# A mixture-of-experts block on TensorE: the second layer follows the first at distance 2 instead of 3, and ScalarE and VectorE exchange two kinds of rounding

## The chip, the cores and the metric

One core of a Trainium2 chip. The metric is the device time of one execution in microseconds; the time before is the median of three runs, and a profiled execution of the same kernel gives the rows below.

## The reference

The input x is (2, 1024, 256): two batches, 1024 tokens, 256 channels. A gate picks two of four experts for each batch. Then, for each batch:

```python
for e in range(E):
    h = gelu(x @ ew1[e] + eb1[e])        # 256 -> 1024
    y = h @ ew2[e] + eb2[e]              # 1024 -> 256
    out = out + w_be[:, e] * mask[e] * y
x = x + out + gelu(x @ sw1 + sb1) @ sw2 + sb2
w = scale * weight * cond; w = w * rsqrt(sum(w * w) + 1e-8)
x = x + einsum('boi,bil->bol', w, x.reshape(b, 256, 1024))
```

The mask takes a third of the tokens away from experts 1 and 2. The last line reshapes (it does not transpose) x before it multiplies.

## The kernel before

**Exactness.** Every product of fp32 matrices is made of three matmuls on operands rounded to fp32r (`hi`) and their remainders (`lo`): hi·hi, hi·lo and lo·hi (function `product`). So each tensor that is multiplied needs a rounding (a copy into fp32r) and a subtraction: x, the weights w1 and w2 of each load, and the hidden activations h.

**Steps and blocks.** Work is cut into 12 steps of 8 blocks, 96 in all. A step is half a batch (512 columns) under one set of weights: steps 0 to 3 are the shared expert (load 0), then two steps for each of the loads 1 to 4 (two experts for batch 0, two for batch 1). A block is one of the eight 128-row pieces of the hidden layer. `first(n)` makes its six matmuls into one of four PSUM banks `hid`; ScalarE evaluates gelu into `gelu` (ring of 3); then h_hi and h_lo are made (rings of 4); `second(n, c)` for c = 0, 1 makes six matmuls into the banks `mlp`, accumulated over the eight blocks of a step. Under an expert with a mask the matmuls take 344 columns instead of 512 (`window`; here load 3, steps 8 and 9).

**TensorE's order.** It is fixed by `LAG`: for each n it runs `first(n)` and then `second(n - LAG)`. The first `LAG` blocks have no second layer beside them; block 0 is `first_of_all`, the rest of them `first_low_last`, which puts off the two matmuls that need w1_lo to the end of the block. `first` in other blocks waits for the whole weights before it starts. In the last step the second layer runs with h as the stationary operand (`second_last`, 12 matmuls of 256 columns a block); its remaining `LAG` blocks and block 95 come behind the last `first`, and then the last products of the conv (`conv(2)`, `mix_last`).

**The other engines** are queues in the order of the blocks, with side work written in by hand (tables `after`, `HIGH_FROM`, `BIAS_FROM`). ScalarE in block n: gelu, then for some n a quarter of a weight matrix rounded (`high_weights`), biases, roundings of x or of the conv's rows. In the first blocks it also rounds the shared weights: `high_w2(0)` behind block 0, `high_w1(3)` behind block 1, `high_w2(3)` behind block 5. VectorE in block n: the cast h_hi (L780), the subtraction h_lo (L782), for j = LAG - 1 and LAG the adding of the step before to `acc` (`add_step`, L699), then side work: token sums, gate, `low_w2(0)` behind block 0, `low_w2(3)` behind block 7 (L711), `low_rows` (L665), and the weights' remainders (`low_weights`, L733 and L735). In the last step both engines scale h by the gate's weight as they split it (L506, L742).

**GpSimd** computes the gate's small numbers and then, at about 64 us, four 128x512 products for the norm of the conv's weights (L433, L436).

**DMA.** SP loads the weights of load n + 1 into `w1_raw`, `w2_raw` when the remainders of load n are made (`w1_ready`, `w2_ready`).

`second` of step 0 waits for its weights piece by piece, in the pieces (0, 2), (2, 4), (4, 6), (6, 8) of the eight blocks:

```python
if t == 0 and c == 0:
    pe.wait_ge(sw2_ready[CHUNK2_OF[j]], 1)
...
pe.wait_ge(h_ready, n + 1)
```

Of the kernel before, what the change touches and what calls it, by code (L numbers as in the profile page):

```python
# [9 lines left out]
ACT = mybir.ActivationFunctionType  # L10
# [15 lines left out]
HC = H // P  # L26
# [44 lines left out]

H_RING, HID_RING, G_RING = 4, 4, 3
WARM_UPS = 8
LAG = 3


W1_CHUNKS = [(0, 1), (1, 2), (2, 4), (4, 6), (6, 8)]
# [20 lines left out]
def build(nc, xt, w1s, w1e, w2s, w2e, b1e, small, mod_it, mod_oi, cond_rep, squares, out):  # L98
    with ExitStack() as ctx:
# [168 lines left out]
        def hid_bank(n):  # L268
            return hid[n % (HID_RING if n < HC * T_LAST else 2)]
# [172 lines left out]
        @block.scalar  # L442
        def _(act):
            act.dma_start(w1_raw[:, 0:1], w1s[:, 0:1]).then_inc(sw1_landed[0], 16)
            act.dma_start(sm[:], small).then_inc(small_landed, 16)
            act.wait_ge(warm_ready, 1)
            nc.scalar.activation(table_warm[:], warm[:, 0:1], ACT.Gelu_apprx_tanh)

            def high_x0(c):
                act.wait_ge(x0_landed[c], 16)  # L450
                nc.scalar.activation(x_hi[:, 0, c], acc[:, 0, c], ACT.Copy).then_inc(x0_hi_ready[c], 1)

            def high_x(grp):
                act.wait_ge(x_landed[grp], 16)
                for c in range(DC):
                    nc.scalar.activation(x_hi[:, grp, c], acc[:, grp, c], ACT.Copy).then_inc(x_hi_ready[grp], 1)

            def high_w1(k):
                a, z = W1_CHUNKS[k]
                act.wait_ge(sw1_landed[k], 16)  # L460
                nc.scalar.activation(w1_hi[:, 0, a:z], w1_raw[:, a:z], ACT.Copy).then_inc(sw1_hi_ready[k], 1)

            def high_w2(k):
                a, z = W2_CHUNKS[k]
                act.wait_ge(sw2_landed[min(k, 1)], 16)
                nc.scalar.activation(w2_hi[:, 0, a:z], w2_raw[:, a:z], ACT.Copy).then_inc(sw2_hi_ready[k], 1)

            def high_rows(k):
                act.wait_ge(turn_landed, 16 * QUARTERS * (TURN_OF_PART[k] + 1))
                for c in range(IC):  # L470
                    nc.scalar.activation(quarters(rows_hi, c), by_quarter(rows, c), ACT.Copy).then_inc(rows_hi_ready, 1)

            def add_biases(b, j):
                if j == 0:
                    act.wait_ge(bias_ready, DC)
                    act.wait_ge(acc_ready, DC * 2 * (b + 1))
                parts = [(h, c, *piece) for h in range(2) for c in range(DC) for piece in pieces(h)]
                for h, c, s, r, rs, i0, i1 in parts[j * len(parts) // HC:(j + 1) * len(parts) // HC]:
                    to = cols(acc, 2 * b + h, c, r, rs, i0, i1)
                    last = nc.scalar.activation(to, to, ACT.Identity, bias=bias[:, c, b, s:s + 1])  # L480
                if j == HC - 1:
                    last.then_inc(biases_added, 1)

            def high_weights(n, j):
                u = n % 2
                q = slice(j % 4 * HC // 4, (j % 4 + 1) * HC // 4)
                if j < 4:
                    if j == 0:
                        act.wait_ge(w1_landed, 16 * n)
                        if n in LAST_STEP_OF_BUFFER:  # L490
                            act.wait_ge(hidden_ready, HC * LAST_STEP_OF_BUFFER[n])
                    last = nc.scalar.activation(w1_hi[:, u, q], w1_raw[:, q], ACT.Copy)  # L492
                else:
                    if j == 4:
                        act.wait_ge(w2_landed, 16 * n)
                        if n in LAST_STEP_OF_BUFFER:
                            act.wait_ge(h_used, HC * LAST_STEP_OF_BUFFER[n])
                    last = nc.scalar.activation(w2_hi[:, u, q], w2_raw[:, q], ACT.Copy)
                last.then_inc(w_hi_ready, 1)

            def scale_high(n):
                act.wait_ge(gelu_ready, n + 1)
                act.wait_ge(h_used, n - H_RING + 1)
                for s, _, _, i0, i1 in pieces(1):
                    k = (SLOTS - 1) * SEG + s
                    last = nc.scalar.activation(of_block(h_hi[:, n % H_RING], i0, i1), of_block(gelu[:, n % G_RING], i0, i1),  # L506
                                                ACT.Copy, scale=coef[:, B - 1, k:k + 1])
                last.then_inc(h_scaled, 1)

            high_w1(0)  # L510
            high_x0(1)
            high_w1(1)
            high_w1(2)

            after = {(0, 0): [(high_w2, 0)], (0, 1): [(high_w1, 3)], (0, 2): [(high_w1, 4), (high_w2, 1)],
                     (0, 3): [(high_w2, 2)], (0, 4): [(high_x, 1)], (0, 5): [(high_w2, 3)],
                     (1, 0): [(high_x, 2)], (1, 3): [(high_x, 3)],
                     (8, 2): [(high_rows, 0)], (10, 3): [(high_rows, 1)], (11, 7): [(high_rows, 2)]}

            for t, (u, h) in enumerate(STEPS):  # L520
                load, b = UNITS[u]
                for j in range(HC):
                    n = HC * t + j
                    act.wait_ge(hidden_ready, n + 1)
                    if n >= G_RING:
                        act.wait_ge(h_ready, n - G_RING + 1)
                    if n == 0:
                        act.wait_ge(small_landed, 16)
                    if j == 0 and load:
                        act.wait_ge(b1_landed, 16 * load)  # L530
                    by = b1[:, load, j:j + 1] if load else of_small("sb1")[:, j:j + 1]
                    nc.scalar.activation(gelu[:, n % G_RING], hid_bank(n)[:], ACT.Gelu_apprx_tanh,  # L532
                                         bias=by).then_inc(gelu_ready, 1)
                    if t == T_LAST:
                        scale_high(n)
                    for load_n, chunk in HIGH_FROM.items():
                        if chunk <= n < chunk + HC:
                            high_weights(load_n, n - chunk)
                    for batch, block_from in BIAS_FROM.items():
                        if block_from <= n < block_from + HC:  # L540
                            add_biases(batch, n - block_from)
                    for what, arg in after.get((t, j), []):
                        what(arg)
            for r in range(RH):
                for c in range(IC):
                    act.wait_ge(last_rows_added, IC * r + c + 1)
                    nc.scalar.activation(last_hi[:, c, last_cols(r)], last_sum[:, c, last_cols(r)], ACT.Copy).then_inc(last_hi_ready, 1)
            act.wait_ge(y_ready, DC * (len(PARTS) + RH))
            r, oc = LAST_BY_ACT
            act.dma_start(out[B - 1, oc, :, (RH + r) * D:(RH + r + 1) * D],  # L550
                          acc[:, GROUPS - 1, oc, last_cols(r)]).then_inc(stored, 16)

        @block.vector
        def _(dve):
# [169 lines left out]
            def high_x0(c):  # L724
                dve.wait_ge(x0_landed[c], 16)
                v.tensor_copy(x_hi[:, 0, c], acc[:, 0, c]).then_inc(x0_hi_ready[c], 1)

            def low_weights(n, j):
                u = n % 2
                q = slice(j % 4 * HC // 4, (j % 4 + 1) * HC // 4)  # L730
                dve.wait_ge(w_hi_ready, HC * (n - 1) + j + 1)
                if j < 4:
                    v.tensor_tensor(w1_lo[:, u, q], w1_raw[:, q], w1_hi[:, u, q], ALU.subtract).then_inc(w1_ready, 1)  # L733
                else:
                    v.tensor_tensor(w2_lo[:, u, q], w2_raw[:, q], w2_hi[:, u, q], ALU.subtract).then_inc(w2_ready, 1)  # L735
# [35 lines left out]
            for t in range(len(STEPS)):  # L771
                for j in range(HC):
# [3 lines left out]
                    else:  # L776
                        if n >= H_RING:
                            dve.wait_ge(h_used, n - H_RING + 1)
                        dve.wait_ge(gelu_ready, n + 1)
                        v.tensor_copy(h_hi[:, n % H_RING], gelu[:, n % G_RING]).then_inc(h_hi_ready, 1)  # L780
                        dve.wait_ge(h_hi_ready, n + 1)
                        v.tensor_tensor(h_lo[:, n % H_RING], gelu[:, n % G_RING], h_hi[:, n % H_RING],  # L782
                                        ALU.subtract).then_inc(h_ready, 1)
                    if t > 0 and j in (LAG - 1, LAG):
# [2 lines left out]
                        what(*of)  # L787
                    for load_n, block_from in HIGH_FROM.items():
                        if block_from < n <= block_from + HC:
                            low_weights(load_n, n - block_from - 1)  # L790
            low_rows(2)
            dve.wait_ge(turn_landed, 16 * QUARTERS * len(TURNS))
# [273 lines left out]
```

## Time and profile before

| | us |
|---|---|
| median of 3 runs | 270.55 (270.48 to 270.58) |
| the profiled execution, its time | 270.89 |
| the profiled execution, its span | 269.1 |
| TensorE busy | 265.2 |
| VectorE busy | 190.6 |
| ScalarE busy | 115.0 |
| GpSimd busy | 23.1 |

The span runs from the first to the last instruction of the profiled execution; its time has launch and end around it. PE is TensorE's matmul, PEld its weight load (which runs beside the matmul ahead of it), DVE VectorE, ACT ScalarE, POOL GpSimd. Busy time counts each instruction from start to end once; a matmul's end is modelled, so the distance from start to start says more than its length.

### The profile page before, as it was taken

The page shows a single profiled execution, that of the slowest core. Times are in us where ns is not written, and L with a number is a line of the kernel's source. Part 1 is how long each engine was busy: PE and PEld are TensorE (multiplying, and loading weights), DVE is VectorE, ACT ScalarE, POOL GpSimd, SP SyncE. Part 2 cuts the span into 40 slices and gives each one's busy share as a digit, 9 for nine tenths or more (in the row PEclk, how much of TensorE's full clock was granted, in tenths as well). Part 3 has the DMA queues.
Part 4 walks back from the last instruction along what each step waited for, and adds up shares of the span by engine and source line. Part 5 has one row for each costly group of instructions (what it writes and reads, how often), then busy time and mean ns, then how long its engine had stood idle before and what let it go on. Part 6 is the DMA issues. An engine that isn't in the chain of part 4 may idle for free.

```text
span 269.1 us, 3805 instructions
## 1 busy us (share of the span) xinstructions
PE 265.2 (99%) x1276; PEld 227.3 (84%) x1276; DVE 190.6 (71%) x406; ACT 115.0 (43%) x212; POOL 23.1 (9%) x60
## 2 busy tenths in 40 slices
PE   8999999999999999999999999999999999999995
PEld 7888888888888888888888888889999988888995
DVE  4788888666997379856468658558989576539365
ACT  4673232222565655354544422247524331276650
POOL 3400000488300000000100000000000000000000
PEclk9999999999999999999999999999999999999999
DMA  6870000006113401240000431300020400140404
GB/s 210 254 284 0 1 0 2 0 1 262 51 22 136 156 4 47 113 159 0 4 2 0 160 118 44 136 25 0 2 80 40 121 2 4 79 158 0 158 4 156
DMA packets 8384, 20.17 MB, mean 75 GB/s; under 512 B 1568, under 2 KB 4384, under 8 KB 7328
## 3 DMA queue, kind: packets, MB, share of 16 engines
q1 hardware_dynamic: 7920, 19.42, 20.5%
q8 instruction: 23, 0.38, 0.6%
q10 hardware_dynamic: 432, 0.30, 0.3%
q14 instruction: 9, 0.07, 0.1%
HBM read 15.52 MB, written 4.19 MB: 73 GB/s over the span
## 4 chain that ended last, share of the span: by engine, by line
PE 99%; DVE 0%; issue 0%
PE mlp L822 16%; PE mlp L821 16%; PE mlp L820 16%; PE hid L821 16%; PE hid L822 16%; PE hid L820 16%; PE hid L817 1%; PE hid L928 0%; PE hid L932 0%; PE hid L929 0%; PE hid L919 0%; PE hid L912 0%; PE hid L914 0%; DVE acc L809 0%; PE hid L916 0%; PE hid L921 0%
## 5 line engine op out<-in xcount | busy, mean ns | idle before, releaser
L532 ACT ACTIVATE gelu<-hid,b 128x512 f32<-128x512 f32 x64 | 44.1, 689 | 93.7 <-PE hid L822 93.6
L780 DVE CAST h_hi<-gelu 128x512 fp32r<-128x512 f32 x88 | 38.0, 432 | 54.2 <-ACT gelu L532 53.8
L821 PE MATMUL hid<-x_lo,w_hi 128*128 128x512 f32 (+1 forms) x186 | 70.3, 378 | 0.0
L820 PE MATMUL hid<-x_hi,w_hi 128*128 128x512 f32 (+1 forms) x186 | 70.3, 378 | 0.0
L822 PE MATMUL hid<-x_hi,w_lo 128*128 128x512 f32 (+1 forms) x186 | 70.3, 378 | 0.0
L822 PE MATMUL mlp<-h_hi,w_lo 128*128 128x512 f32 (+1 forms) x176 | 66.4, 377 | 0.0
L821 PE MATMUL mlp<-h_lo,w_hi 128*128 128x512 f32 (+1 forms) x176 | 66.4, 377 | 0.0
L820 PE MATMUL mlp<-h_hi,w_hi 128*128 128x512 f32 (+1 forms) x176 | 66.4, 377 | 0.0
L782 DVE TENSOR_TENSOR h_lo<-gelu,h_hi 128x512 fp32r<-128x512 f32 x88 | 64.2, 729 | 3.0
L820 PEld LDWEIGHTS hid<-x_hi,w_hi 128*128 128x128 f32 x186 | 34.9, 188 | 6.0
L822 PEld LDWEIGHTS hid<-x_hi,w_lo 128*128 128x128 f32 x186 | 34.9, 188 | 6.0
L821 PEld LDWEIGHTS hid<-x_lo,w_hi 128*128 128x128 f32 x186 | 34.9, 188 | 6.0
L532 ACT ACTIVATE gelu<-hid,sm 128x512 f32<-128x512 f32 x32 | 22.0, 688 | 41.4 <-PE hid L822 41.2
L821 PEld LDWEIGHTS mlp<-h_lo,w_hi 128*128 128x128 f32 x176 | 33.1, 188 | 5.7
L820 PEld LDWEIGHTS mlp<-h_hi,w_hi 128*128 128x128 f32 x176 | 33.0, 188 | 5.7
L822 PEld LDWEIGHTS mlp<-h_hi,w_lo 128*128 128x128 f32 x176 | 33.0, 188 | 5.6
L699 DVE SCALAR_TENSOR_TENSOR acc<-mlp,coef,acc 128x170 f32<-128x170 f32 (+2 forms) x58 | 15.9, 338 | 0.0
L742 DVE SCALAR_TENSOR_TENSOR h_lo<-gelu,coef,h_hi 128x170 fp32r<-128x170 f32 (+1 forms) x24 | 8.0, 390 | 10.1 <-ACT h_hi L506 10.1
L492 ACT ACTIVATE w_hi<-w_raw 128x512 fp32r<-128x512 f32 x16 | 10.0, 624 | 2.7 <-DMA w_raw<-in_w1e_dram 2.7
L733 DVE TENSOR_TENSOR w_lo<-w_raw,w_hi 128x512 fp32r<-128x512 f32 x16 | 10.9, 684 | 0.1
L480 ACT ACTIVATE acc<-acc,bias 128x170 f32<-128x170 f32 (+2 forms) x32 | 11.0, 392 | 0.0
L735 DVE TENSOR_TENSOR w_lo<-w_raw,w_hi 128x512 fp32r<-128x512 f32 x16 | 10.9, 684 | 0.0
(152 smaller groups left out, 207.3 us busy)
## 6 DMA issues: line engine op xcount, KB each, us to landing
w_raw<-in_w1e_dram SPq DMA_DIRECT2D x4, 1024.0 KB, 4.9
w_raw<-in_w2e_dram SPq DMA_DIRECT2D x4, 1024.0 KB, 4.8
squares_dram<-turned SPq DMA_DIRECT2D x4, 512.0 KB, 2.8
acc<-in_xt_dram SPq DMA_DIRECT2D x3, 512.0 KB, 7.5
rows<-squares_dram SPq DMA_DIRECT2D x12, 128.0 KB, 2.9
out_dram<-acc SPq DMA_DIRECT2D x6, 256.0 KB, 2.1
w_raw<-in_w1s_dram SPq DMA_DIRECT2D x3, 256.0 KB, 4.4
w_raw<-in_w2s_dram SPq DMA_DIRECT2D x1, 768.0 KB, 5.8
```

The source lines that it names most:

```text
L480: last = nc.scalar.activation(to, to, ACT.Identity, bias=bias[:, c, b, s:s + 1])
L492: last = nc.scalar.activation(w1_hi[:, u, q], w1_raw[:, q], ACT.Copy)
L532: nc.scalar.activation(gelu[:, n % G_RING], hid_bank(n)[:], ACT.Gelu_apprx_tanh, bias=by).then_inc(gelu_ready, 1)
L699: last = v.scalar_tensor_tensor(out=to, in0=of, scalar=coef[:, b, k:k + 1], in1=to, op0=ALU.mult, op1=ALU.add)
L733: v.tensor_tensor(w1_lo[:, u, q], w1_raw[:, q], w1_hi[:, u, q], ALU.subtract).then_inc(w1_ready, 1)
L735: v.tensor_tensor(w2_lo[:, u, q], w2_raw[:, q], w2_hi[:, u, q], ALU.subtract).then_inc(w2_ready, 1)
L742: last = v.scalar_tensor_tensor(out=of_block(h_lo[:, n % H_RING], i0, i1), in0=of_block(gelu[:, n % G_RING], i0, i1), scalar=coef[:, B - 1 ...
L780: v.tensor_copy(h_hi[:, n % H_RING], gelu[:, n % G_RING]).then_inc(h_hi_ready, 1)
L782: v.tensor_tensor(h_lo[:, n % H_RING], gelu[:, n % G_RING], h_hi[:, n % H_RING], ALU.subtract).then_inc(h_ready, 1)
L820: nc.tensor.matmul(to, s_hi, m_hi, start=first, stop=False)
L821: nc.tensor.matmul(to, s_hi, m_lo, start=False, stop=False)
L822: return nc.tensor.matmul(to, s_lo, m_hi, start=False, stop=final)
```

## The change

`LAG` goes from 3 to 2. In all steps but the last, ScalarE evaluates gelu twice from the same PSUM bank, first into `h_hi` (rounded as it is written), then into `gelu`; VectorE's cast L780 is gone, and it only subtracts. The rounding of the experts' weights (`high_weights`) moves from ScalarE, where it stood behind gelu of block n, to VectorE, one block later, right ahead of `low_weights`. The roundings of the shared weights and of x stay where they were.

```diff
-LAG = 3
+LAG = 2
...
-            def high_weights(n, j):
...
-                    last = nc.scalar.activation(w1_hi[:, u, q], w1_raw[:, q], ACT.Copy)
...
-                    last = nc.scalar.activation(w2_hi[:, u, q], w2_raw[:, q], ACT.Copy)
-                last.then_inc(w_hi_ready, 1)
...
+                    if t < T_LAST:
+                        if n >= H_RING:
+                            act.wait_ge(h_used, n - H_RING + 1)
+                        nc.scalar.activation(h_hi[:, n % H_RING], hid_bank(n)[:], ACT.Gelu_apprx_tanh,
+                                             bias=by).then_inc(h_hi_ready, 1)
                     nc.scalar.activation(gelu[:, n % G_RING], hid_bank(n)[:], ACT.Gelu_apprx_tanh,
                                          bias=by).then_inc(gelu_ready, 1)
                     if t == T_LAST:
                         scale_high(n)
-                    for load_n, chunk in HIGH_FROM.items():
-                        if chunk <= n < chunk + HC:
-                            high_weights(load_n, n - chunk)
...
+            def high_weights(n, j):
+                u = n % 2
+                q = slice(j % 4 * HC // 4, (j % 4 + 1) * HC // 4)
+                if j < 4:
+                    if j == 0:
+                        dve.wait_ge(w1_landed, 16 * n)
+                        if n in LAST_STEP_OF_BUFFER:
+                            dve.wait_ge(hidden_ready, HC * LAST_STEP_OF_BUFFER[n])
+                    last = v.tensor_copy(w1_hi[:, u, q], w1_raw[:, q])
+                else:
+                    if j == 4:
+                        dve.wait_ge(w2_landed, 16 * n)
+                        if n in LAST_STEP_OF_BUFFER:
+                            dve.wait_ge(h_used, HC * LAST_STEP_OF_BUFFER[n])
+                    last = v.tensor_copy(w2_hi[:, u, q], w2_raw[:, q])
+                last.then_inc(w_hi_ready, 1)
...
                         if n >= H_RING:
                             dve.wait_ge(h_used, n - H_RING + 1)
+                        dve.wait_ge(h_hi_ready, n + 1)
                         dve.wait_ge(gelu_ready, n + 1)
-                        v.tensor_copy(h_hi[:, n % H_RING], gelu[:, n % G_RING]).then_inc(h_hi_ready, 1)
-                        dve.wait_ge(h_hi_ready, n + 1)
                         v.tensor_tensor(h_lo[:, n % H_RING], gelu[:, n % G_RING], h_hi[:, n % H_RING],
                                         ALU.subtract).then_inc(h_ready, 1)
...
                         if block_from < n <= block_from + HC:
+                            high_weights(load_n, n - block_from - 1)
                             low_weights(load_n, n - block_from - 1)
```

## Rows read from the trace of the kernel before

**Rows 1.** The page: span and busy time of TensorE and VectorE

```profile
span 269.1 us, 3805 instructions
...
PE 265.2 (99%) x1276; PEld 227.3 (84%) x1276; DVE 190.6 (71%) x406; ACT 115.0 (43%) x212; POOL 23.1 (9%) x60
```

**Rows 2.** Waits: waiting engine, tile and line, releaser, us in total, times, longest

```profile
ACT gelu L532 <- PE hid L822: 134.8, 88, 4.8
...
PE hid L817 <- DVE warm L747: 1.0, 1, 1.0
```

**Rows 3.** Timeline of blocks 0 to 2: start, us, engine, line, operation, idle before

```profile
7.44 0.67 ACT L532 ACTIVATE gelu<-hid,sm 128x512 f32<-128x512 f32 x1
...
7.57 0.69 DVE L706 TENSOR_TENSOR w_lo<-w_raw,w_hi 128x512 fp32r<-128x512 f32 x1 [1.04 <-ACT w_hi L461]
...
8.01 0.62 ACT L466 ACTIVATE w_hi<-w_raw 128x512 fp32r<-128x512 f32 x1
8.20 0.19 PEld L928 LDWEIGHTS hid<-x_hi,w_hi 128*128 128x128 f32 x1
...
8.68 0.69 DVE L782 TENSOR_TENSOR h_lo<-gelu,h_hi 128x512 fp32r<-128x512 f32 x1
...
9.29 0.69 DVE L711 TENSOR_TENSOR w_lo<-w_raw,w_hi 128x512 fp32r<-128x512 f32 x1
...
9.56 0.19 PEld L820 LDWEIGHTS hid<-x_hi,w_hi 128*128 128x128 f32 x1
```

**Rows 4.** Timeline: VectorE in block 7, and the first weight load of S(6)

```profile
23.01 0.43 DVE L780 CAST h_hi<-gelu 128x512 fp32r<-128x512 f32 x1 [0.19 <-ACT gelu L532]
...
23.48 0.69 DVE L782 TENSOR_TENSOR h_lo<-gelu,h_hi 128x512 fp32r<-128x512 f32 x1
24.09 0.68 DVE L711 TENSOR_TENSOR w_lo<-w_raw,w_hi 128x512 fp32r<-128x512 f32 x1
...
27.24 0.19 PEld L820 LDWEIGHTS mlp<-h_hi,w_hi 128*128 128x128 f32 x1
```

**Rows 5.** Timeline around 64 us: VectorE's h_lo(22), GpSimd's products, ScalarE's wait

```profile
64.28 3.22 DVE L782 TENSOR_TENSOR h_lo<-gelu,h_hi 128x512 fp32r<-128x512 f32 x1
64.41 2.54 POOL L433 TENSOR_TENSOR mod_p<-mod_nat,cond_row 128x512 f32<-128x512 f32 x2
66.40 0.63 ACT L492 ACTIVATE w_hi<-w_raw 128x512 fp32r<-128x512 f32 x1 [2.69 <-DMA w_raw<-in_w1e_dram]
...
67.03 2.55 POOL L436 TENSOR_TENSOR mod_p<-mod_p 128x512 f32<-128x512 f32 x2
```

**Rows 6.** Timeline of step 8: VectorE in blocks 65, 66 and 70, loads of F(72), S(69)

```profile
180.47 0.69 DVE L782 TENSOR_TENSOR h_lo<-gelu,h_hi 128x512 fp32r<-128x512 f32 x1
...
182.83 0.69 DVE L782 TENSOR_TENSOR h_lo<-gelu,h_hi 128x512 fp32r<-128x512 f32 x1
183.44 1.00 DVE L699 SCALAR_TENSOR_TENSOR acc<-mlp,coef,acc 128x170 f32<-128x170 f32 x3
...
184.34 0.68 DVE L733 TENSOR_TENSOR w_lo<-w_raw,w_hi 128x512 fp32r<-128x512 f32 x1
...
192.21 0.19 PEld L820 LDWEIGHTS hid<-x_hi,w_hi 128*128 128x128 f32 x1
...
192.51 0.69 DVE L782 TENSOR_TENSOR h_lo<-gelu,h_hi 128x512 fp32r<-128x512 f32 x1
...
193.17 0.19 PEld L820 LDWEIGHTS mlp<-h_hi,w_hi 128*128 128x128 f32 x1
```

**Rows 7.** Timeline of the tail: S(92) to S(95), VectorE's scaling of h(95)

```profile
254.69 0.28 PE L820 MATMUL mlp<-w_hi,h_hi 128*128 128x256 f32 x1
...
256.74 1.01 DVE L742 SCALAR_TENSOR_TENSOR h_lo<-gelu,coef,h_hi 128x170 fp32r<-128x170 f32 x3 [1.81 <-ACT h_hi L506]
...
258.88 0.19 PEld L820 LDWEIGHTS mlp<-w_hi,h_hi 128*128 128x128 f32 x1
...
259.00 0.28 PE L820 MATMUL mlp<-w_hi,h_hi 128*128 128x256 f32 x1
```

More of the change, by code:

```diff
@@ L482, in add_biases @@
                     last.then_inc(biases_added, 1)
-            def high_weights(n, j):
[L485 to L491, printed above, removed]
-                    last = nc.scalar.activation(w1_hi[:, u, q], w1_raw[:, q], ACT.Copy)
[L493 to L497, printed above, removed]
-                    last = nc.scalar.activation(w2_hi[:, u, q], w2_raw[:, q], ACT.Copy)
-                last.then_inc(w_hi_ready, 1)
             def scale_high(n):
```

## The prediction, made before the change was run

> Blocks are named as in the code: F(n) is the first layer's six matmuls for block n (0 to 95), S(n) the second layer's. Times are of the profiled execution before.
>
> **What bounds the kernel now.** I read the page's busy times first. TensorE works for all but 3.9 us of the span, VectorE for 71% [rows 1]. Next the waits: TensorE's only long one is 1.0 us, ahead of its first matmul [rows 2]; the long waits are those of ScalarE for TensorE. So from about 7 us on TensorE never waits, and the end moves in two ways alone: other matmuls, or a new wait. The change leaves every matmul as it is. Work moved between ScalarE and VectorE saves nothing by itself; it matters where a wait of TensorE ends. A wait once opened is paid in full, since no later gap absorbs it. I therefore went through the timeline for how early each input of TensorE is, and kept the places where little is left.
>
> **The frame.** Six matmuls of 512 columns take 1.36 us (weight loads at 8.20 and 9.56) [rows 3], so a block of F and S takes 2.72. With distance 3 the order is F(n+3), S(n); with 2 it is F(n+2), S(n). One more S stands ahead of each F. Measured from F(n), the results of block n are wanted 2.72 us earlier. All margins shrink by that.
>
> **The new chain of a block.** Before: gelu, cast (0.47 from start to next start, 23.01 to 23.48), subtraction [rows 4]. After: two ACTIVATEs, the second starting 0.57 behind the first (two successive ScalarE starts, 7.44 and 8.01 [rows 3]), then the subtraction. It ends 0.10 to 0.11 later. VectorE is rid of 88 casts and takes over 32 of the same form: (88 - 32) x 0.43 = 24 us less busy, which buys nothing while TensorE doesn't wait. In a block with weights VectorE has the same work as before (one cast, two subtractions), the h subtraction now ahead of the cast. For a signal between engines I take 0.06, between 0 and the 0.08 by which GpSimd's second pair follows its first (66.95 to 67.03) [rows 5].
>
> **Start, F(2).** With distance 3, blocks 1 and 2 multiply w_lo last; with 2 only block 1 does, and F(2) waits for w_lo at its beginning. That subtraction ends at 7.57 + 0.69 = 8.26, its signal at 8.32; TensorE wants to load at 8.20 [rows 3]. **0.12**.
>
> **Start, S(0).** It now comes right behind F(2), wanted at 9.56 + 0.12 = 9.68. It needs h(0) and the second layer's first weights, and ScalarE rounds these behind both gelus: gelus from 7.44 and 8.01, rounding from 8.58, done 9.20. VectorE subtracts h from 8.78 (8.68 + 0.10), then w_lo from 8.78 + 0.61 = 9.39 (the pitch of two subtractions, 8.68 to 9.29) to 10.07, signal 10.13 [rows 3]. 10.13 - 9.68 = **0.45**.
>
> **Start, S(6).** It needs the last piece of the shared w2_lo, which VectorE makes behind h(7). Before, that ran 24.09 to 24.77 and S(6) loaded at 27.24: 2.5 us of margin. Now 24.77 + 0.11 + 0.06 = 24.94 against 27.24 - 2.72 = 24.52 [rows 4]. **0.42**.
>
> **The tail.** Behind F(95) stand three blocks of S before, two now. One costs (259.00 - 254.69) / 3 = 1.44. F(95), and with it ScalarE's and VectorE's scaling of h(95), come 1.44 later in TensorE's own order: 256.74 + 1.01 + 1.44 + 0.06 = 259.25, and the load is wanted at 258.88 [rows 7]. **0.37**. The row sums and the last conv follow from there; their stores only shift.
>
> **Step 8, where windows make a block shorter.** F and S take 0.96 each (192.21 to 193.17), and VectorE has the weights of load 4, the adding of step 7 and the low rows. The adding moves one block forward, into blocks 65 and 66. h_lo(65) starts at 180.47 + 0.11 = 180.58; the block's work (0.61, adding 0.90, cast 0.47, subtraction 0.61) lasts until 183.17, when h(66) is ready too. From h_lo(66) to h_lo(70) before took 192.51 - 182.83 = 9.68, with one adding (0.90) that is now earlier. h(70) is done at 183.17 + 8.78 + 0.69 + 0.06 = 192.70. In this frame S(70) loads where S(69) did, less 1.36 - 0.96: 193.17 - 0.40 = 192.77 [rows 6]. Margin 0.07: **0** in the sum, up to 0.3 in the range. This cover is used up; each 0.1 more on VectorE there would be a stall.
>
> **Around 64 us, GpSimd.** h_lo(22) took 3.22 us instead of 0.69, while GpSimd's first two products ran [rows 5]. It ended at 67.50; now, with GpSimd's chain and this one both about 0.1 later, at 67.6, signal 67.67. S(22) loads 16 blocks behind S(6): 27.24 + 16 x 2.72 = 70.76 before, now 68.04. Margin 0.37: **0**. VectorE also takes over the wait for the expert's weights that held ScalarE for 2.69 us until 66.40 [rows 5]. Behind it would queue h_lo(24), and TensorE behind that; but VectorE reaches it only behind h_lo(22) and h_lo(23), past 67.6, so it costs nothing.
>
> The rows show h_lo(22) held until the first pair of products was done (66.95), then finishing in 0.55. The Trainium skill says that VectorE with two SBUF inputs, or in a two-port mode as for a cast, and GpSimd take the shared port pair as an exclusive lock for a whole instruction ("SBUF — State Buffer", section "SBUF: two separate sides"). The trace agrees on the blocking (3.22 against 0.69). By that rule the weights' casts, new on VectorE, can be held too; it would be a loss where h_lo(22) is held for the second pair as well, which is rival A.
>
> **The sum.** 0.12 + 0.45 + 0.42 + 0.37 = 1.36 us. Against the profiled execution: span 269.1 to 270.5, its time 270.89 (1.8 around the span) to 272.25. The median of the runs, 0.34 under it, goes from 270.55 to 271.9. Signals at 0 to 0.08 give 1.12 to 1.44; with the 0.3 of step 8 the likeliest case reaches from 271.6 to 272.4.
>
> **Rivals.** What a run can tell from no change is about 0.2%, 0.54 us.
> A. GpSimd holds h_lo(22) through its second pair, until 67.03 + 2.55 + 0.10 = 69.68; it ends 70.23, signal 70.29, 2.25 past 68.04: 274.2. For it: the first pair let nothing in between. Against: VectorE got in at 66.95, between the pairs, as its end shows. 0.07.
> B. VectorE becomes the bound in step 8: if its pieces in blocks 66 to 70 cost 0.1 to 0.2 more each, S(70) is 0.4 to 0.9 late: 272.3 to 272.8. For it: the margin of 0.07 and no idle time. Against: the same instructions as before. 0.12.
> C. The start costs nothing, because the shared weights arrive in another order than I lay out; the tail's 0.37 is left: 270.9, no measurable change. Against: every time used there is a row. 0.12.
> D. Faster: the matmuls lose time to VectorE's traffic. Six of 512 columns take 1.36, 0.227 each, where 512 columns at 2.4 GHz are 0.213. Over some 1,200 matmuls 0.013 is 16 us; VectorE's work falls by 24 of 191 us. If the loss goes with it, an eighth, 2.0 us, comes back: 270.55 + 1.36 - 2.0 = 269.9. It decides from 0.0016 us a matmul ((1.36 + 0.54) / 1,200). For it: the windowed matmuls, beside a full VectorE, lose 0.96 / 6 - 344 / 2,400 = 0.017. Against: 16 blocks at different VectorE loads kept the pitch of 2.72, and I take the loss as fixed. 0.06.
> My forecast 0.63. Faster 0.06 (D), same 0.12 (C), slower 0.82. The range 270.9 to 273.0 takes in C, the forecast and B (0.87); it leaves out A and D.
>
> **What would show it.** In the waits of the changed kernel: TensorE for VectorE's w_lo of the second layer, twice (about 0.45 and 0.42, near 10 and 27 us), once at w_lo of the first layer (0.12), and once for h_lo in the last step (0.37); none at S(22), close to none at S(70). Matmul pitch 0.227 as now, granted clock as before. The prediction is wrong if TensorE's busy time changes by over 0.5 us, if a wait for h_lo of a microsecond or more stands near 70 us, or if the waits at the start are missing.

## The result and the profile after

The changed kernel takes 272.09 us (median of 5 runs, 271.54 to 272.46), the kernel before 270.55 beside it (270.36 to 270.93). The ratio is 1.0051, 95% interval 1.0040 to 1.0061: slower by 1.4 us by the ratio and 1.5 by the medians, where 1.36 was forecast. The profiled execution has a span of 270.6 us against 269.1.

The page of the changed kernel, which answers to [rows 1]: span, then busy times.

```profile
span 270.6 us, 3808 instructions
...
PE 266.3 (98%) x1276; PEld 226.9 (84%) x1276; DVE 165.4 (61%) x350; ACT 148.8 (55%) x268; POOL 20.2 (7%) x60
```

VectorE has 25 us less to do and ScalarE 34 more, and neither shows in the time. The waits are where the time is. These are all of TensorE's waits of the changed kernel for VectorE from the first blocks' `w_lo` on (engine, what waited, for what: us in total, times, longest), beside the one wait of [rows 2]; PEld, the weight load, is the instruction that waits; the 0.2 of PE for `w_lo` is a part of the longest of these waits.

```profile
PEld mlp L822 <- DVE w_lo L696: 1.1, 2, 0.6
PE hid L819 <- DVE warm L749: 1.0, 1, 1.0
...
PEld hid L822 <- DVE w_lo L691: 0.4, 1, 0.4
...
PEld mlp L822 <- DVE h_lo L744: 0.3, 1, 0.3
...
PE mlp L822 <- DVE w_lo L696: 0.2, 1, 0.2
```

L696 makes the shared w2_lo, L691 the shared w1_lo, L744 scales h in the last step. That is the list of the forecast: two waits for w2_lo, one for w1_lo, one for h_lo at the end. The timeline of the changed kernel at these places answers to [rows 3, 4, 7]:

```profile
7.84 0.69 DVE L691 TENSOR_TENSOR w_lo<-w_raw,w_hi 128x512 fp32r<-128x512 f32 x1 [1.15 <-ACT w_hi L461]
7.96 0.61 PE L934 MATMUL hid<-x_hi,w_lo 128*128 128x512 f32 x2
8.59 0.19 PEld L822 LDWEIGHTS hid<-x_hi,w_hi 128*128 128x128 f32 x1 [0.43 <-DVE w_lo L691]
...
9.71 0.68 DVE L696 TENSOR_TENSOR w_lo<-w_raw,w_hi 128x512 fp32r<-128x512 f32 x1
9.88 0.39 PE L824 MATMUL hid<-x_hi,w_lo 128*128 128x512 f32 x1
10.45 0.19 PEld L822 LDWEIGHTS mlp<-h_hi,w_hi 128*128 128x128 f32 x1 [0.62 <-DVE w_lo L696]
10.45 0.50 PE L822 MATMUL mlp<-h_hi,w_hi 128*128 128x512 f32 x1 [0.19 <-DVE w_lo L696]
10.79 0.40 PE L823 MATMUL mlp<-h_lo,w_hi 128*128 128x512 f32 x1
...
26.41 0.68 DVE L696 TENSOR_TENSOR w_lo<-w_raw,w_hi 128x512 fp32r<-128x512 f32 x1
26.70 0.39 PE L824 MATMUL hid<-x_hi,w_lo 128*128 128x512 f32 x1
27.15 0.19 PEld L822 LDWEIGHTS mlp<-h_hi,w_hi 128*128 128x128 f32 x1 [0.49 <-DVE w_lo L696]
...
259.32 1.01 DVE L744 SCALAR_TENSOR_TENSOR h_lo<-gelu,coef,h_hi 128x170 fp32r<-128x170 f32 x3 [1.81 <-ACT h_hi L489]
260.02 0.28 PE L824 MATMUL hid<-w_hi,h_lo 128*128 128x256 f32 x1
260.38 0.19 PEld L822 LDWEIGHTS mlp<-w_hi,h_hi 128*128 128x128 f32 x1 [0.29 <-DVE h_lo L744]
```

In each case the weight load starts 0.05 or 0.06 us behind the end of VectorE's instruction (8.53 to 8.59, 10.39 to 10.45, 27.09 to 27.15, 260.33 to 260.38), so VectorE's instruction is what it waited for.

Two sizes can be read. The load is late by its distance from the start of the matmul ahead of it, beside which it runs when nothing holds it: at S(0) 10.45 - 9.88 = 0.57. What TensorE loses is read from start to start: the matmuls at 9.88, 10.45 and 10.79 span 0.91 where two of 0.227 take 0.45, a loss of 0.46. In the same way for the others (at F(2) the matmul ahead is the second of the two at 7.96, which starts near 8.18):

| wait of TensorE | forecast | load late by | lost |
|---|---|---|---|
| F(2), for w1_lo | 0.12 | 0.41 | 0.29 |
| S(0), for w2_lo(0) | 0.45 | 0.57 | 0.46 |
| S(6), for w2_lo(3) | 0.42 | 0.45 | 0.33 |
| S(95), for h_lo(95) | 0.37 | 0.36 | 0.35 |
| sum | 1.36 | | 1.43 |

The span grew by 1.5.

Step 8, the changed kernel's VectorE in blocks 65, 66 and 70 and TensorE's load of S(70), which answer to [rows 6]:

```profile
183.16 0.69 DVE L783 TENSOR_TENSOR h_lo<-gelu,h_hi 128x512 fp32r<-128x512 f32 x1 [1.66 <-PE mlp L824]
...
185.74 0.69 DVE L783 TENSOR_TENSOR h_lo<-gelu,h_hi 128x512 fp32r<-128x512 f32 x1
...
194.51 0.68 DVE L783 TENSOR_TENSOR h_lo<-gelu,h_hi 128x512 fp32r<-128x512 f32 x1
...
195.28 0.19 PEld L822 LDWEIGHTS mlp<-h_hi,w_hi 128*128 128x128 f32 x1
```

h_lo(70) ends at 195.19, its signal is due at 195.25, and S(70) loads at 195.28, in its turn. From h_lo(66) to h_lo(70) it is 8.77 us; 8.78 was worked out.

### The profile page after: what moved, and what is told of

It is laid out like the page before. It is cut to its first block, busy times and chain, and to the rows that moved or that the text cites. A ratio compares the mean times of both kernels' runs of the same rounds, so it can differ in the third digit from the quotient of the medians.

```text
span 270.6 us, 3808 instructions
## 1 busy us (share of the span) xinstructions
PE 266.3 (98%) x1276; PEld 226.9 (84%) x1276; DVE 165.4 (61%) x350; ACT 148.8 (55%) x268; POOL 20.2 (7%) x60
## 4 chain that ended last, share of the span: by engine, by line
PE 93%; DMA 2%; DVE 2%; ACT 1%; issue 1%; SPq 0%; DVEq 0%
PE mlp L822 16%; PE mlp L823 16%; PE mlp L824 16%; PE hid L823 15%; PE hid L824 15%; PE hid L822 15%; DMA w_raw<-in_w1s_dram 2%; ACT gelu L520 1%; DVE h_lo L783 1%; DVE w_lo L696 0%; ACT h_hi L489 0%; DVE h_lo L744 0%; SPq L289 0%; ACT h_hi L518 0%; DVE acc L811 0%
## 5 line engine op out<-in xcount | busy, mean ns | idle before, releaser
L783 DVE TENSOR_TENSOR h_lo<-gelu,h_hi 128x512 fp32r<-128x512 f32 x88 | 62.0, 705 | 83.3 <-PE mlp L824 71.9
L518 ACT ACTIVATE h_hi<-hid,b 128x512 fp32r<-128x512 f32 x56 | 38.6, 690 | 65.1 <-PE hid L824 65.1
L822 PE MATMUL hid<-x_hi,w_hi 128*128 128x512 f32 (+1 forms) x188 | 71.2, 379 | 0.0
L823 PE MATMUL hid<-x_lo,w_hi 128*128 128x512 f32 (+1 forms) x188 | 71.1, 378 | 0.0
L824 PE MATMUL hid<-x_hi,w_lo 128*128 128x512 f32 (+1 forms) x188 | 71.1, 378 | 0.0
L518 ACT ACTIVATE h_hi<-hid,sm 128x512 fp32r<-128x512 f32 x32 | 22.0, 689 | 33.8 <-PE hid L824 33.8
L744 DVE SCALAR_TENSOR_TENSOR h_lo<-gelu,coef,h_hi 128x170 fp32r<-128x170 f32 (+1 forms) x24 | 8.1, 393 | 10.1 <-ACT h_hi L489 10.0
```

The lines of the kernel that those rows point to most:

```text
L518: nc.scalar.activation(h_hi[:, n % H_RING], hid_bank(n)[:], ACT.Gelu_apprx_tanh, bias=by).then_inc(h_hi_ready, 1)
L744: last = v.scalar_tensor_tensor(out=of_block(h_lo[:, n % H_RING], i0, i1), in0=of_block(gelu[:, n % G_RING], i0, i1), scalar=coef[:, B - 1 ...
L822: nc.tensor.matmul(to, s_hi, m_hi, start=first, stop=False)
L823: nc.tensor.matmul(to, s_hi, m_lo, start=False, stop=False)
L824: return nc.tensor.matmul(to, s_lo, m_hi, start=False, stop=final)
```

## The experiments

Each ran with the kernel before beside it on the same chip; ratios are to that kernel.

**swap_d3: the exchange without the shorter distance.**

```diff
-LAG = 2
+LAG = 3
```

> The changed kernel with the distance set back to 3: gelu evaluated twice and the experts' weights rounded on VectorE stay. My theory (all the loss is in four waits of TensorE that the shorter distance opens): w2_lo(0) is ready near 10.4 us and S(0) loads near 10.9, S(6) and the tail have 2.7 and 1.4 us more, so no wait of TensorE after its first microseconds: 270.6, within 0.2% of the kernel before, ratio 0.999 to 1.001. Rival (the exchange of work between ScalarE and VectorE costs, for example through the two gelus in a chain): about half of the loss or more stays, 271.3 or above.

Measured: 270.88 us, ratio 1.0007 (0.9999 to 1.0016). In its profile TensorE has no wait after its first block. Two gelus on ScalarE and the weights on VectorE cost nothing that can be told apart. The rival, half of the loss or more, falls.

**dist2_only: the distance without the exchange.** The edit is to the kernel before.

```diff
-LAG = 3
+LAG = 2
```

> The kernel before with distance 2 alone; casts on VectorE and weights on ScalarE as before. My theory: F(2) and S(0) together 0.47 (w2_lo(0) done 9.97 + 0.06 against 9.56), S(6) 24.77 + 0.06 - 24.52 = 0.31, tail 0.37: 1.15, 271.7, ratio 1.004. The second gelu adds only about 0.1 to each of two waits. Rival (the exchange is what costs): 270.6. Second rival (distance 2 needs the exchange, since VectorE's casts make it late in step 8 or around 64 us): waits for h_lo there, 272.5 or above.

Measured: 271.91 us, ratio 1.0043 (1.0030 to 1.0056). Its waits of TensorE are the same four:

```profile
PEld mlp L820 <- DVE w_lo L711: 0.8, 2, 0.5
...
PEld hid L820 <- DVE w_lo L706: 0.7, 1, 0.7
...
PEld mlp L820 <- DVE h_lo L742: 0.3, 1, 0.3
```

The shorter distance is the cause, with or without the exchange, and no wait for h_lo in step 8 or near 64 us stands among them.

**start3: distance 3 for the first eight blocks.**

```diff
+START_LAG = 3
...
-                elif n < LAG:
+                elif n < START_LAG:
                     first_low_last(n)
+                elif n <= HC:
+                    first(n)
+                    both_chunks(n - START_LAG, None)
+                    if n == HC:
+                        both_chunks(n - LAG, None)
```

> The changed kernel with distance 3 for the first eight blocks (blocks 1 and 2 with w_lo last, F(3) to F(8) with S three behind), then S(5) and S(6) both behind F(8), and distance 2 from there. My theory: the waits at F(2), S(0) and S(6), 0.29 + 0.45 + 0.33 = 1.07 in the trace of the changed kernel, vanish; the tail's 0.35 stays: 271.0 (270.8 to 271.3). Rival (a wait moved shows up later, or a steady cost per block): 271.7 or above.

Measured: 271.06 us, ratio 1.0013 (1.0004 to 1.0022). The three waits of the start are gone from its profile, the tail's is there. About 1 us of the loss is the start's.

**tail3: S(92) held back.**

```diff
-                    if n < HC * len(STEPS) - 1:
+                    if n < HC * len(STEPS) - 2:
...
-                for n in range(N_LAST - LAG, N_LAST):
+                for n in range(N_LAST - LAG - 1, N_LAST):
```

> The changed kernel with S(92) kept back behind F(95), so that three blocks of S cover the splitting of h(95). My theory: the wait of 0.35 before S(95) vanishes, nothing else moves: 0.35 below the changed kernel, 271.7; in the profile no wait of TensorE for h_lo in the last step. Rival (the wait only hides another one, such as the conv's rows): as the changed kernel, 272.1.

Measured: 272.01 us, ratio 1.0055 (1.0041 to 1.0068): no gain, against my expectation. The timeline of this run, where S(94) begins:

```profile
255.80 1.01 DVE L744 SCALAR_TENSOR_TENSOR h_lo<-gelu,coef,h_hi 128x170 fp32r<-128x170 f32 x3 [1.81 <-ACT h_hi L489]
...
256.87 0.39 PE L822 MATMUL mlp<-w_hi,h_hi 128*128 128x256 f32 x1 [0.17 <-DVE h_lo L744]
```

The edit brought F(95) forward, right behind F(94), so h(95) was early. But the blocks of S that stand behind the last F run in two halves, the first halves of all of them first. So only the first half of S(92), 0.72 us, was still between F(94) and S(94), where all of S(92) had been: now h_lo(94), done at 256.81, was late by 0.4. Moving cover from one block to the next moves the wait.

**last3: the whole last step at distance 3.**

```diff
-                    if n < HC * len(STEPS) - 1:
+                    if HC * T_LAST + LAG < n < HC * len(STEPS) - 1:
                         for r in range(RH):
-                            second_last(n - LAG, r)
+                            second_last(n - LAG - 1, r)
...
-                for n in range(N_LAST - LAG, N_LAST):
+                for n in range(N_LAST - LAG - 1, N_LAST):
```

> The changed kernel with distance 3 from block 91 on: the sharper form of the run that kept back one block only, where the wait for h_lo moved from S(95) to S(94) and stayed 0.4. My theory: with every S of the last step one block later the wait is gone: 0.35 below the changed kernel, 271.7. Rival (the last step's wait can't be removed, something else is due next): as the changed kernel, 272.1.

Measured: 271.88 us, ratio 1.0037 (1.0024 to 1.0051). Its profile has no wait in the last step, only those of the start. The ratio moved by 0.0014 (0.4 us) from the changed kernel's; the intervals overlap, so it is the trace that shows it.

**both_ends3: distance 3 at both ends, 2 between** (the edits of start3 and last3 together).

> The changed kernel with distance 3 for the first eight blocks and again from block 91 on (F(90) without an S behind it), distance 2 for the blocks between. My theory: no wait of TensorE is left after its first microseconds, so the whole loss is gone: 270.6, ratio 0.999 to 1.0015, although 80 blocks run at distance 2 with two gelus. Rival (a steady cost of distance 2 or of the exchange): 271.2 or above.

Measured: 270.87 us, ratio 1.0010 (1.0001 to 1.0019). All of TensorE's waits in its profile:

```profile
PE hid L820 <- DVE warm L750: 1.0, 1, 1.0
PEld hid L820 <- DVE warm L750: 1.0, 1, 1.0
PEld hid L917 <- DVE x_lo L704: 0.4, 1, 0.4
PEld hid L919 <- ACT x_hi L452: 0.4, 1, 0.4
...
PEld hid L924 <- DVE x_lo L704: 0.2, 1, 0.2
PEld hid L915 <- ACT w_hi L462: 0.2, 1, 0.2
```

They belong to the first block, as before the change. Distance 2 over some 80 blocks costs nothing that can be told from swap_d3 (1.0010 against 1.0007); the waits are at the ends alone. What stays open is the 0.2 to 0.3 us by which this run and swap_d3 lie above the kernel before. For swap_d3 the interval takes in 1, for this run it just doesn't; no wait shows it (the spans of the two profiled executions, 268.7 and 268.8, are below 269.1), and I can't say what it is.

**w2lo3_early: the last shared w2_lo one block sooner.**

```diff
-                     (0, 4): [(low_w2, 2)], (0, 5): [(low_x, 1)], (0, 7): [(low_w2, 3)],
-                     (0, 6): [(sum_tokens, 0)], ...
+                     (0, 4): [(low_w2, 2)], (0, 5): [(low_x, 1)],
+                     (0, 6): [(low_w2, 3), (sum_tokens, 0)], ...
```

> The changed kernel with the last piece of the shared w2_lo made behind block 6 instead of block 7. My theory: the wait of 0.33 at S(6) vanishes and nothing takes its place: 271.75. Rival: the wait at the start hides another (the token sums now end later, so h_lo(7) or x_lo is late): no gain, 272.1.

Measured: 271.71 us, ratio 1.0037 (1.0023 to 1.0051). The interval overlaps that of the changed kernel; the trace decides. One wait for w2_lo is left where there were two:

```profile
PEld mlp L822 <- DVE w_lo L696: 0.5, 1, 0.5
```

Nothing took its place. That wait was an order in VectorE's queue, not a lack of time.

**f2_low_last: block 2 multiplies w1_lo last.**

```diff
-                elif n < LAG:
+                elif n <= LAG:
                     first_low_last(n)
+                    if n == LAG:
+                        both_chunks(0, None)
```

> The changed kernel with block 2 also multiplying w_lo last, so that F(2) does not wait for it. My theory, read from the trace of the changed kernel: what sets S(0) is w2_lo(0), ready at 10.4 whatever TensorE does; F(2) without its wait of 0.29 only comes to S(0) sooner and waits there. The two terms are one of 0.6 to 0.75: no gain, 272.1. Rival (two independent waits, as the sum of the prediction treats them): 0.3 less, 271.8.

Measured: 272.06 us, ratio 1.0045 (1.0030 to 1.0059): no gain, as expected. By itself its trace doesn't decide. The wait at F(2) is gone and that at S(0) is 0.34, not the 0.7 I expected; but the same 0 and 0.33 stand in the profiles of tail3 and w2lo3_early, whose start is that of the changed kernel. What differs is when the weights land. ScalarE's rounding of the third piece of w1, which waits for its DMA, in the changed kernel and in tail3:

```profile
7.18 0.63 ACT L461 ACTIVATE w_hi<-w_raw 128x512 fp32r<-128x512 f32 x1 [1.24 <-DMA w_raw<-in_w1s_dram]
```

```profile
6.18 0.63 ACT L461 ACTIVATE w_hi<-w_raw 128x512 fp32r<-128x512 f32 x1 [0.36 <-DMA w_raw<-in_w1s_dram]
```

It starts between 6.18 and 7.22 in the profiles of this study, and in those at distance 2 F(2) and S(0) lose from 0.33 (it starts at 6.18) to 0.75 and more (7.18 and later) together. So two profiles are to be compared in which it starts alike. In f2_low_last it starts at 6.75, in pool_twice (below), whose start is that of the changed kernel, at 6.76. S(0) loads at 10.02 in the one, without a wait at F(2), and at 10.04 in the other, with one. That is what the theory says: S(0) comes when w2_lo(0) is ready, whatever F(2) does. The sizes that I expected were wrong because TensorE itself came to F(1) 0.29 later here (7.03 for 6.74).

**add_late: the adding of a step one block later.**

```diff
-                    if t > 0 and j in (LAG - 1, LAG):
-                        add_step(t - 1, j - LAG + 1)
+                    if t > 0 and j in (LAG, LAG + 1):
+                        add_step(t - 1, j - LAG)
```

> The changed kernel with the adding of a step back in blocks 2 and 3 of the next step instead of 1 and 2, as it stood before. In the trace of the changed kernel h_lo(70) ends at 195.19 and S(70) loads its weights at 195.21. My theory of step 8 (VectorE full, margin 0.02): the adding of 0.9 us falls back into the full stretch, h_lo(70) ends near 195.85, a new wait of TensorE of about 0.6 for h_lo near 195 us: 272.7. Rival (there is slack in VectorE's queue that I don't see): no new wait, 272.1.

Measured: 272.80 us, ratio 1.0075 (1.0061 to 1.0088), 0.7 above the changed kernel. Its timeline at S(70):

```profile
195.06 0.69 DVE L783 TENSOR_TENSOR h_lo<-gelu,h_hi 128x512 fp32r<-128x512 f32 x1
...
195.80 0.19 PEld L822 LDWEIGHTS mlp<-h_hi,w_hi 128*128 128x128 f32 x1 [0.63 <-DVE h_lo L783]
```

S(70) loads 0.67 behind the start of the matmul ahead of it (195.13), and 0.6 is lost. (In the changed kernel it loads at 195.28, not at 195.21 as I wrote above, so the margin there is 0.03.) The full stretch of VectorE is real and its margin in the changed kernel is nearly nothing: `LAG` also moved the adding, and that kept step 8 free of a wait.

**pool_twice: GpSimd's first pair of products made twice** (the extra pair into a scratch tile).

```diff
+        spare = sb("spare", [P, B, DC, D])
...
             for b in range(B):
+                g.tensor_tensor(spare[:, b], mod_nat[:], cond_row[:, b]..., ALU.mult)
+            for b in range(B):
                 last = g.tensor_tensor(mod_p[:, b], mod_nat[:], cond_row[:, b]..., ALU.mult)
```

> The changed kernel with GpSimd's first pair of 128x512 products made twice (the extra pair goes to a scratch tile), four in a row without a wait. Lock theory (GpSimd's products, back to back, keep VectorE's two-input subtraction out until the last of them): h_lo(22) is held 2.5 us longer, until about 71.4, S(22) wants to load at 70.6: a wait of 0.6 to 1.0 for h_lo, 272.9. Rival (VectorE gets in between two products, as the lock is given up after each): h_lo(22) takes 1.9 to 2.3 as before, 272.1.

Measured: 272.73 us, ratio 1.0067 (1.0050 to 1.0084), 0.6 above the changed kernel by the medians; the intervals overlap, the trace decides:

```profile
65.36 2.52 POOL L434 TENSOR_TENSOR spare<-mod_nat,cond_row 128x512 f32<-128x512 f32 x2
67.85 2.53 POOL L436 TENSOR_TENSOR mod_p<-mod_nat,cond_row 128x512 f32<-128x512 f32 x2
...
66.55 4.38 DVE L786 TENSOR_TENSOR h_lo<-gelu,h_hi 128x512 fp32r<-128x512 f32 x1 [2.03 <-PE mlp L827]
...
70.98 0.50 PE L825 MATMUL mlp<-h_hi,w_hi 128*128 128x512 f32 x1 [0.43 <-DVE h_lo L786]
```

Four products in a row end at 70.38; the subtraction, which takes 0.69 alone, ends 0.55 later, at 70.93, and S(22) loses 0.7.

**dist1: distance 1.**

```diff
-LAG = 2
+LAG = 1
```

> The changed kernel with distance 1. By the margins in the trace of the changed kernel (2.93 us in a plain block, 1.33 in a windowed one) another 2.72 or 1.92 us goes: 0.2 stays in a plain block, minus 0.6 in a windowed one, where the chain then sets the pitch (2.13 instead of 1.92, 3 us over step 8 and 9, more with VectorE's side work), and the waits at the start grow to about 5, the tail's to 1.8, the backlog of step 8 to 2.7, the expert's weights near 70 us to 1 or more: 12 to 16 us in all, 283 to 287. Rival (each step of distance costs the same): another 1.4, 273.5.

Measured: 288.99 us, ratio 1.0667 (1.0650 to 1.0685): 17 us above the changed kernel, some 2 more than the top of what I expected. Its waits:

```profile
PEld mlp L822 <- DVE h_lo L783: 7.3, 12, 1.2
PEld mlp L822 <- DVE w_lo L696: 6.4, 4, 3.2
```

The cost of distance is not even: next to nothing between the ends while every margin holds, then 12 waits for h_lo at once. Part of what I had missed is the clock. The stretches around the wait at S(6) (us, PE busy with its count, granted clock):

```profile
27.00:30.70 3.70, 0.98 (x5) 1.00 0.00 0
30.70:33.80 3.10, 3.04 (x7) 0.50 0.00 0
```

After nearly 3 us without work the granted clock was at 0.50, 1.2 GHz. The first of the seven matmuls behind it took 0.60 from its start to the next, the others 0.43, instead of 0.227: some 1.5 us lost beyond the wait.

## Why the prediction was right, and where it was not

*The mechanism* held: from TensorE's view nothing but the distance changed, and both halves were run alone (swap_d3, dist2_only). The four waits that it named are the four that came, and no other behind the first block.

*S(6) and the tail* came as worked out: loads late by 0.45 and 0.36 for 0.42 and 0.37. The step from there to the time was too simple. I took the lateness of a load as the loss; with 512 columns 0.11 or 0.12 of the lateness comes back at each of three places (0.41, 0.57 and 0.45 against 0.29, 0.46 and 0.33). A load that nothing holds starts some 0.23 ahead of its matmul there (S(22): 70.58 and 70.81), which is a likely reason and was not tested. At the tail, with 256 columns and 0.12 between them, next to nothing comes back.

*F(2)* was mis-sized, its load late by 0.41 for 0.12, and S(0) with it by 0.57 for 0.45. I treated 7.57, the start of w1_lo's subtraction in one profile [rows 3], as fixed; in the changed kernel it is 7.84. It follows ScalarE's rounding of the third piece of w1, 6.90 there and 7.18 here, which waits for a DMA whose landing moves by a microsecond between profiles; F(2)'s wait is 0 in some of them. The same rounding stands ahead of gelu of block 0 in ScalarE's queue (7.72 for 7.44), and behind that stands the rounding of w2: so S(0) hangs on the same DMA. In the five profiles at distance 2 with two gelus in which the rounding starts at 6.75 or later, S(0) loads 3.26 to 3.28 behind it; in dist2_only, with one gelu in between, 3.16. At distance 3 block 2 multiplied w1_lo last and took up the swing. The two errors, 0.35 too much (what comes back) and about 0.4 too little (the start), nearly cancel in the sum. That the sum came within 0.1 of the loss is luck to that extent. Whether the exposed start also makes the changed kernel's runs differ more is not shown: they spread over 0.9 us, but so do those of swap_d3, and those of the kernel before over 0.8 in the longest series.

*The range for the signal* was a little wide: at 0 to 0.08 I moved all four terms, but the signal at F(2) also moves the time at which S(0) is wanted, so the sum goes from 1.18 to 1.42 and not from 1.12 to 1.44.

*Step 8* had a margin of 0.07 on paper and 0.03 in the trace (195.25 to 195.28), and no wait. Rival B's condition, dearer pieces, did not come. add_late makes VectorE late there by other means and loses 0.6, inside the 0.4 to 0.9 that was priced.

*GpSimd* was wrong by its margin. I took its chain as 0.1 late, like VectorE's, and 0.37 us of cover for S(22). It has 1.65: h_lo(22) ends at 68.87, its signal is due 0.06 later, the load is at 70.58.

```profile
65.79 2.53 POOL L433 TENSOR_TENSOR mod_p<-mod_nat,cond_row 128x512 f32<-128x512 f32 x2
...
66.96 1.91 DVE L783 TENSOR_TENSOR h_lo<-gelu,h_hi 128x512 fp32r<-128x512 f32 x1 [2.02 <-PE mlp L824]
```

I let GpSimd's products move with the blocks. They came 1.38 later than before (64.41 to 65.79), and h_lo(22) 2.68 (64.28 to 66.96), so they had less of it left to hold: 1.91 for 3.22. From the first gate instruction (52.96) to the products GpSimd took 12.8 us; in dist2_only, with VectorE's casts, 14.1 (52.61 to 66.71). The prediction allowed for no such gain; it lay in a margin, so it did not reach the sum. Rival A's event (h_lo(22) held through the second pair) did not occur in the changed kernel. pool_twice brings about one like it, with a third and fourth product right behind the first two, and S(22) loses 0.7.

*Rival C* (a start that costs nothing) falls with start3. *Rival D* falls with the pitch: the matmuls start 0.227 apart beside a VectorE with 25 us less work, as before. swap_d3, which has the same work moved and no new wait, is not faster either.

*One test that I named was bad.* TensorE's busy time rose by 1.1 us, past the 0.5 that I set as a sign of error, and nothing was wrong: a matmul's end is modelled, so a short wait hides in busy time. At S(0) the row says 0.19 idle where 0.46 was lost. Short losses have to be read from start to start.

## What to carry to other kernels

A shorter pipeline distance was paid for here at the two ends and nearly in the fullest stretch, not in the steady state, as long as every margin held there; at distance 1 it was paid for there too. Before shortening one, list for every input of the bounding engine, weights of the first blocks and side work too, how early it is, and subtract a whole block. Moving work between engines that do not bound the kernel changed nothing here, as it made nobody late. If a distance must be short, keep it long at the start, where DMA arrival swings, and over the last step; moving a single block only moves the wait.

## What the runs showed of the hardware

GpSimd's products with the conv's weights, run back to back, kept VectorE's two-input subtraction out across instructions, not for one: 3.22 us behind two [rows 5], 4.38 with four, each time ending 0.55 behind the last product. The Trainium skill calls the shared port pair an exclusive lock that the loser waits for through the whole instruction ("SBUF — State Buffer", section "SBUF: two separate sides"). The trace agrees on the blocking, and here it outlasts the instruction: the boundaries between these products, which start 1.25 us apart, did not let VectorE in.

Not every boundary is like that. In the changed kernel, beside GpSimd's second pair, the squares of L436:

```profile
68.39 2.88 POOL L436 TENSOR_TENSOR mod_p<-mod_p 128x512 f32<-128x512 f32 x2
```

```profile
69.69 0.69 DVE L783 TENSOR_TENSOR h_lo<-gelu,h_hi 128x512 fp32r<-128x512 f32 x1 [0.82 <-PE mlp L824]
70.30 1.27 DVE L721 CAST w_hi<-w_raw 128x512 fp32r<-128x512 f32 x1
```

The first square ends at 69.76. h_lo(23) starts at 69.69 and takes its usual 0.69, so it got in between the two, and the second square took 1.55 us where it took 1.22 before. Why this boundary lets VectorE in and the others do not stays open. The weights' cast that follows was held in its turn, 1.27 instead of 0.42, as the prediction thought possible; TensorE had time there and lost nothing.

The reverse holds too, on the smallest instructions. GpSimd's L405 and L406 on 2x1 elements with VectorE beside them, in dist2_only:

```profile
57.96 0.43 DVE L780 CAST h_hi<-gelu 128x512 fp32r<-128x512 f32 x1 [0.89 <-ACT gelu L532]
58.04 0.40 POOL L405 TENSOR_TENSOR rt<-rt 2x1 f32<-2x1 f32 x1
58.42 0.69 DVE L782 TENSOR_TENSOR h_lo<-gelu,h_hi 128x512 fp32r<-128x512 f32 x1
58.51 1.00 POOL L406 TENSOR_TENSOR rt<-rt,minus_one 2x1 f32<-2x1 f32 x1
```

The same two in the changed kernel, where VectorE does nothing from 57.44 to 58.80:

```profile
57.39 0.18 POOL L405 TENSOR_TENSOR rt<-rt 2x1 f32<-2x1 f32 x1
57.65 0.54 POOL L406 TENSOR_TENSOR rt<-rt,minus_one 2x1 f32<-2x1 f32 x1
```

Beside a cast the one takes 0.40 instead of 0.18, beside a subtraction the other 1.00 instead of 0.54. Where the subtraction falls on a small instruction of the changed kernel it is the other way round: L414 takes 0.72 there (61.53, with h_lo from 61.52) and 0.17 in dist2_only. So GpSimd's small instructions take longer beside either of VectorE's, and the changed kernel has only one of the two left in a block. That this is why its chain is 1.3 us shorter is an inference from the two kernels; it was not run by itself.
